# A state-space layer and a mixture-of-experts attention layer on eight cores: first output-projection work moved into the last head, first feed-forward turns moved into the last projection pass

## What was changed

- The buffers of the Wo stage are laid out so that the first of them exist beside attention's: `psG` is attention's `psV`, `o2r` its `v_aug[0]`, `ostk[0]` its weight buffers `wvG`.
- After the first 512-column block of the last head is written, the same queue reads all heads' first block back (`ostk_ld`), before it writes the head's other blocks. TensorE makes the first head's gates three groups of scores before the end; VectorE makes their product ahead of the last block's normalisation. The wait for all blocks moves from the first pass to the second.
- The gates' columns are ordered so that the two halves `j` of a head lie in different groups of 32 rows; the matmuls go through `j` first. The top-2 gating writes them in this order with four operations where it had one.
- In the last pass, tiles 0 to 3 of the feed-forward are read back, turned on TensorE at heads 9, 10, 12 and 14 and copied by ScalarE ahead of the last two normalisations. W1's loads are issued ahead of the stores of tiles 12 and 13, W2's behind the reads of tiles 2 and 3.

```diff
@@ top-2 gating
-            inc(v.tensor_tensor(two(go_tm[:, b * 256:(b + 1) * 256]), half(gsc[:], 128),
-                                half(sg[:], 128), op=OP.mult), "tk")
+            for j in range(2):
...
+                for y in range(2):
+                    last = v.tensor_tensor(o[:, :, y], i2(gsc)[:, :, :, y], i2(sg)[:, :, :, y],
+                                           op=OP.mult)
+            inc(last, "tk")
@@ gates, now ahead of attention's blocks
+    def gates(t, P, h):
+        for r in range(2):
+            for j in range(2):
+                g, c = (h // 8) * 2 + j, (h % 8) * 2 + r
+                if r == 0 and P + h > 0:
+                    wge(t, "om", gix(P, h, j) - 2)
+                last = t.matmul(psG[j][:, r * TP:(r + 1) * TP],
+                                c_sel[32 * g:32 * g + 32, c * 128:(c + 1) * 128],
+                                gvo_f[32 * g:32 * g + 32, P * TP:(P + 1) * TP],
+                                start=True, stop=True)
+                if r == 1:
+                    inc(last, "gg")
@@ attention, the queue's stream
             for qc in range(NQC - 1):
                 o_spill(NQC * h + qc)
+                if h == HH - 1 and qc == 0:
+                    wge(sync, "os0", 16 * (NQC * h // 2 + 1))
+                    for q in range(4):
+                        ostk_ld(sync, 0, 4 * q, 4 * q + 4, f"okp{q}")
@@ attention, TensorE and VectorE
+            if x == NU - 3:
+                wge(t, "vm", 16 * HH)
+                wge(t, "csel", 16)
+                gates(t, 0, 0)
...
+        wge(v, "okp0", 32)
+        wge(v, "av", UPH * (HH - 1))
+        om_dve(v, 0, 0)
         norm(NU // 8 - 1)
@@ the Wo stage, TensorE
-        wge(t, "on", NQC * HH)
...
+        wge(t, "ex", NU)
         for P in range(NP):
             for h in range(HH):
...
+                if P == 1 and h == 0:
+                    wge(t, "on", NQC * HH)
+                if P == NP - 1 and h in TURNS:
+                    turn(t, TURNS.index(h))
@@ the Wo stage, ScalarE
         for i in range(16):
+            if i == 14:
+                wge(s, "om", gix(5, HH - 1, 1))
+                for k in range(4):
+                    evac_tr(s, k)
@@ the Wo stage, the queue's stream
+                if P == NP - 1:
+                    tm_ld(sync, 0)
+                    tm_ld(sync, 1)
+                    for j in range(8):
+                        w_ld(j)
                 for i in (2 * P - 2, 2 * P - 1):
...
+                    aln_st(i)
+        for i in (2, 3):
+            tm_ld(sync, i)
+        for j in range(8, 16):
+            w_ld(j)
         for i in (14, 15):
...
@@ the feed-forward
-        wge(t, "e1", 16)
         wge(t, "om", cnt["om"])
...
-        for i in range(4):
-            turn(i)
...
                 if i >= 2:
                     wge(t, "f1", i - 1)
+                else:
+                    wge(t, "e1", 16)
```

More of the change, by code:

```diff
@@ L998, in _build @@
             for m in range(128):
-                selnp[32 * g + (c // 4) * 8 + 2 * (c % 4) + m // 64, c, m] = 1
+                selnp[32 * g + (c // 2) * 4 + 2 * (c % 2) + m // 64, c, m] = 1
     selpat = nc.inline_tensor(selnp.reshape(128, 16 * 128), name="selpat").ap()
@@ L1302, in q_dve @@
                                 half(sg[:], 0), op=OP.mult), "vf")
-            inc(v.tensor_tensor(two(go_tm[:, b * 256:(b + 1) * 256]), half(gsc[:], 128),
-                                half(sg[:], 128), op=OP.mult), "tk")
+            for j in range(2):
+                o = go_tm[:, b * 256 + j * 128:b * 256 + (j + 1) * 128].rearrange(
+                    "p (x y h e) -> p x y h e", x=2, y=2, h=8)
+                i2 = lambda ap: ap[:, j * 256 + 128:j * 256 + 256].rearrange(
+                    "p (x h y e) -> p x h y e", x=2, h=8, y=2)
+                for y in range(2):
+                    last = v.tensor_tensor(o[:, :, y], i2(gsc)[:, :, :, y], i2(sg)[:, :, :, y],
+                                           op=OP.mult)
+            inc(last, "tk")
         elif nm == "km":
@@ L1380, in _build @@
     attT = [sbh(f"attT{i}", [128, 1024], BF16) for i in range(NATT)]
-    wvG = [sbh(f"wvG{i}", [128, 8 * 512], BF16) for i in range(2)]
+    wvA = sbh("wvA", [128, 16 * 512], BF16)
+    wvG = [wvA[:, i * 4096:(i + 1) * 4096] for i in range(2)]
     ost2 = [sbh(f"ost2_{i}", [64, 512], BF16) for i in range(2)]
@@ L1389, in _build, with om_dve, ostk_ld @@
     mksem("vm", "sc", "ex", "av", "vp", "vv", "rl", "on", "one", "hq0", "hq1")
+    NP, TP = 8, 256
+    WLS = [f"wl{j}" for j in range(16)]
+    mksem("gg", "om", "oa", "e1", "e2", "e3", "e5", "okp0", "okp1", "okp2", "okp3",
+          "ok0", "ok1", "sr0", "sr1", "as0", "as1", "lnc")
+    gix = lambda P, h, j: (P * HH + h) * 2 + j + 1
+    oix = lambda P, h, tl: (P * HH + h) * 2 + tl + 1
+    ostk = [wvA, None]
+    o2r = v_aug[0]
+    psG = psV
+    def gates(t, P, h):
[10 more added lines that the diff above has]
+                    inc(last, "gg")
+    def om_dve(v, P, h):
+        b = P // 2
+        for j in range(2):
+            wge(v, "gg", gix(P, h, j))
+            if P * HH + h >= 2:
+                wge(v, "oa", oix(P, h, 1) - 4)
+            os_ = ostk[b % 2]
+            src = bass.AP(os_[:].tensor, os_[:].offset + h * 512 + (P % 2) * TP,
+                          [os_[:].ap[0], [0, 2], [1, TP]])
+            s0 = ((h % 2) * 4 + 2 * j) * TP
+            inc(v.tensor_tensor(
+                o2r[:, s0:s0 + 2 * TP].rearrange("p (r c) -> p r c", r=2), src,
+                psG[j][:].rearrange("p (r c) -> p r c", r=2), op=OP.mult), "om")
+    def ostk_ld(sync, b, h0, h1, sem):
+        for hf in range(2):
+            dma(sync, sem,
+                ostk[b % 2][64 * hf:64 * hf + 64, h0 * 512:h1 * 512].rearrange(
+                    "p (h c) -> p h c", h=h1 - h0),
+                d_osp[h0:h1, :, b * 512:(b + 1) * 512].rearrange("h p c -> p h c"))
     @block.gpsimd
@@ L1404, in _ @@
                 wge(gp, "sl", 8)
-            dma(gp, f"fw{h % 2}", wvG[h % 2][:].rearrange("p (k c) -> p k c", k=8),
+            dma(gp, f"fw{h % 2}", wvG[h % 2].rearrange("p (k c) -> p k c", k=8),
                 d_wv[h].rearrange("k p c -> p k c"))
@@ L1624, in _build @@
     pso = lambda name, shape, dt: esO.enter_context(nc.psum_tensor(name, list(shape), dt))
-    ostk = [sbo(f"ostk{i}", [128, HH * 512], BF16) for i in range(2)]
-    o2r = sbo("o2r", [128, 8 * TP], BF16)
+    ostk[1] = sbo("ostk1", [128, HH * 512], BF16)
+    sbo("o2r_place", [128, 8 * TP], BF16)
     xO = [sbo(f"xO{i}", [128, D], F32) for i in range(2)]
+    srcrl = [sbo(f"srcrl{i}", [128, D], BF16) for i in range(2)]
+    sbo("ostk_place", [128, HH * 512], BF16)
+    pso("psG_place", [128, 1024], F32)
     g1b = sbo("g1b", [128, D], F32)
     b1b = sbo("b1b", [128, D], F32)
-    srcrl = [sbo(f"srcrl{i}", [128, D], BF16) for i in range(2)]
     alnO = [sbo(f"alnO{i}", [128, D], BF16) for i in range(2)]
@@ L1637, in _build, with tm_ld, turn, evac_tr @@
     psAcc = pso("psAcc", [128, 3 * 1024], F32)
-    psG = [pso(f"psG{j}", [128, 512], F32) for j in range(2)]
-    gix = lambda P, h, j: (P * HH + h) * 2 + j + 1
-    oix = lambda P, h, tl: (P * HH + h) * 2 + tl + 1
+    for new, old in zip(["ttH", "teH", "h1", "hr2", "h2", "f1", "f2", "f3", "f4", "f5", "f6", "fo",
[3 rows of a table added]
+        mksem_after(new, old)
+    AS_DONE = [16 * (i // 2 + 1) for i in range(16)]
+    TURNS = [9, 10, 12, 14]
+    alnT = wvA[:, 0:4096]
+    tmH = [wvA[:, 4096 + i * 1024:5120 + i * 1024] for i in range(2)]
+    psTr = psAcc[:, 1024:1536].bitcast(BF16)
+    def tm_ld(sync, i):
+        if i == 0:
+            wge(sync, "om", gix(5, HH - 1, 1))
+        wge(sync, f"as{i % 2}", AS_DONE[i])
+        if i >= 2:
+            wge(sync, "ttH", i - 1)
+        dma(sync, f"tm{i % 2}", tmH[i % 2], d_asp[i * 128:(i + 1) * 128, :])
+    def turn(t, i):
+        if i == 0:
+            wge(t, "e1", 14)
+        wge(t, f"tm{i % 2}", 16 * (i // 2 + 1))
+        if i >= 1:
+            wge(t, "teH", i)
+        for k in range(8):
+            last = t.transpose(psTr[:, k * 128:(k + 1) * 128],
+                               tmH[i % 2][:, k * 128:(k + 1) * 128], c_id[:])
+        inc(last, "ttH")
+    def evac_tr(s, i):
+        wge(s, "ttH", i + 1)
+        if i >= 4 and i % 4 == 0:
+            wge(s, "h1", 32 * (i // 4))
+        dst = alnT.rearrange("p (k c) -> p k c", k=8)[:, :, (i % 4) * 128:(i % 4 + 1) * 128]
+        inc(s.copy(dst, psTr.rearrange("p (k c) -> p k c", k=8)), "teH")
     o2t = lambda h, pr: o2r[:, ((h % 2) * 4 + pr) * TP:((h % 2) * 4 + pr + 1) * TP]
@@ L1665, in _ @@
                 if h + 1 < HH:
-                    gates(P, h + 1)
+                    gates(t, P, h + 1)
                 elif P + 1 < NP:
-                    gates(P + 1, 0)
+                    gates(t, P + 1, 0)
                 wge(t, "om", gix(P, h, 1))
+                if P == 1 and h == 0:
+                    wge(t, "on", NQC * HH)
```

(63 more changed lines are left out.)

## The program it belongs to

```python
x = x + layernorm(mamba(layernorm(x)))                       # not touched
src = layernorm(x)
gv, go = gate(src, Wsel_v), gate(src, Wsel_o)                # top 2 of 8 experts, 16 heads
v   = einsum('bsd,bhse,hedp->bhsp', src, gv, Wv)
att = softmax(q @ k.T / 8)
o   = einsum('bhst,bhtp->bhsp', att, v)
src2 = einsum('bhsp,bhse,hepd->bsd', o, go, Wo)              # the "Wo" stage
src = ln(src + src2, ln1_g, ln1_b)
src2 = relu(src @ W1 + b1) @ W2 + b2                         # the feed-forward, 4096 wide
x = x + layernorm(ln(src + src2, ln2_g, ln2_b))
```

## Baseline

| what | us or share |
|---|---|
| median of 3 runs (lowest) | 3846.36 (3843.32) |
| the profiled execution, its time | 3847.8 |
| its span (slowest core; all: 3816.0 to 3846.2) | 3846.2 |
| TensorE busy, whole span | 82% |
| VectorE / ScalarE busy, whole span | 62% / 55% |
| 2760 to 2800: TensorE busy, granted clock, DMA share | 12.79 of 40 us, 0.71, 0.82 |
| 2800 to 3292: the same | 486.71 of 492 us, 1.00, 0.14 |
| 3292 to 3366: the same | 37.70 of 74 us, 0.75, 0.82 |
| 3366 to 3780: the same | 406.92 of 414 us, 0.99, 0.15 |

### Its profile

The page is one execution under the profiler, slowest core; times in us unless marked ns, Lnnn a source line. Parts: engine busy times, 40 slices in busy tenths (PEclk is TensorE's granted clock), DMA queues, the critical chain, the costliest instruction groups (busy, mean ns, idle before and its releaser), DMA issues.

```text
span 3846.2 us, 59244 instructions; the slowest of 8 cores (3816.0 to 3846.2 us)
## 1 busy us (share of the span) xinstructions
PE 3142.7 (82%) x16677; PEld 1468.3 (38%) x16992; DVE 2381.1 (62%) x2741; ACT 2132.2 (55%) x3136; POOL 1305.5 (34%) x799
## 2 busy tenths in 40 slices
PE   5777666767767776777699999999789999699997
PEld 2333333333333333333344444444334444244443
DVE  6779998998999899866574444444234444312333
ACT  4677776777777777755366666666600000133432
POOL 1349997887888787750000000000000000000000
PEclk9877897888988998888899999999999999899998
DMA  6522224323332433223657666431431100611111
GB/s 154 61 36 46 43 40 117 118 84 72 106 109 84 73 115 126 80 76 99 85 75 104 87 88 88 60 82 22 142 68 39 33 23 17 204 48 49 61 61 44
DMA packets 152118, 300.01 MB, mean 78 GB/s; under 512 B 16986, under 2 KB 64730, under 8 KB 149756
## 3 DMA queue, kind: packets, MB, share of 16 engines
q1 hardware_dynamic: 127408, 228.03, 21.2%
q0 software_dynamic: 24240, 67.91, 13.3%
q10 hardware_dynamic: 156, 0.27, 0.0%
HBM read 324.39 MB, written 77.40 MB: 104 GB/s over the span
## 4 chain that ended last, share of the span: by engine, by line
PE 57%; DVE 15%; issue 11%; ACT 10%; DMA 3%; SPq 3%; POOL 1%; DVEq 0%; ACTq 0%; POOLq 0%
PE psV L1495 11%; PE psAcc L1679 11%; DVE mid L764 10%; PE psH L1863 6%; PE psS L1509 5%; PE psP L1524 5%; ACT mid L793 5%; PE psH L1876 5%; SPq L196 2%; PE psO L365 2%; PE psXZ L474 2%; PE psXZ L810 2%; PE psG L1657 2%; PE psXZ L566 2%; PE psY L826 1%
## 5 line engine op out<-in xcount | busy, mean ns | idle before, releaser
L764 DVE TENSOR_TENSOR_SCAN mid<-mid,hcol,psXZ 128x512 f16<-128x512 f32 x1024 | 1224.1, 1260 | 150.6 <-PE psXZ L810 68.1
L856 POOL TENSOR_TENSOR mid<-mid,cb_sb 128x1024 f16<-128x1024 f16 x512 | 1082.6, 2124 | 261.3 <-DVE mid L764 225.6
L793 ACT ACTIVATE mid<-mid,c_pk 128x512 f32<-128x512 f32 x1024 | 698.3, 715 | 136.6 <-DVE mid L764 132.8
L810 PE MATMUL psXZ<-dgall,uT 128*128 128x128 bf16 x4096 | 415.9, 231 | 411.3 <-DVE mid L764 390.8
L1571 ACT ACTIVATE attT<-psS 128x1024 bf16<-128x1024 f32 x512 | 521.8, 1023 | 262.2 <-PE psS L1509 257.6
L810 PEld LDWEIGHTS psXZ<-dgall,uT 128*128 128x128 bf16 x4096 | 287.7, 103 | 742.3 <-issue 690.2
L1495 PE MATMUL psV<-wvG,act_a 128*128 128x512 bf16 x1994 | 516.9, 380 | 23.1 <-DVE vgt L1588 19.9
L1588 DVE TENSOR_TENSOR vgt<-psV,gv_tm 128x512 bf16<-128x512 f32 x256 | 176.9, 691 | 402.8 <-PE psV L1495 402.8
L826 PE MATMUL psY<-mid,c_id 128*128 128x512 f16 x1024 | 337.6, 415 | 12.0 <-POOL mid L856 10.5
L1732 DVE TENSOR_TENSOR o2r<-ostk,psG 128x512 bf16<-128x512 bf16 x256 | 164.5, 684 | 290.1 <-PE psG L1657 281.0
L196 POOL DMA_DIRECT2D wvG<-wv x16 | 14.6, 911 | 895.7 <-PE psV L1495 643.1
(11 more groups left out here) (215 smaller groups left out, 3781.5 us busy)
## 6 DMA issues: line engine op xcount, KB each, us to landing
woD<-woutb SPq DMA_DIRECT2D x192, 256.0 KB, 2.8
wzD<-wzb SPq DMA_DIRECT2D x64, 256.0 KB, 2.9
wvG<-wv POOLq DMA_DIRECT2D x16, 1024.0 KB, 12.2
wob<-wo POOLq DMA_DIRECT2D x16, 1024.0 KB, 30.1
woD<-wqkb SPq DMA_DIRECT2D x48, 256.0 KB, 2.6
cb_sb<-xp_d SPq DMA_DIRECT2D x32, 256.0 KB, 11.9
w1b<-w POOLq DMA_DIRECT2D x8, 1024.0 KB, 31.6
w2b<-w POOLq DMA_DIRECT2D x8, 1024.0 KB, 29.1
```

What stands on the lines that cost most here:

```text
L764: inc(v.tensor_tensor_scan(h_band[:, (g % NH) * TW:(g % NH + 1) * TW], daD[g % NDA][:], psX[:, (g % NX) * TW:(g % NX + 1) * TW], hcol[:, c ...
L793: inc(s.activation(daD[g % NDA][:], dtD[di % 2][:], AF.Exp, scale=c_A[:, dc * NN + n: dc * NN + n + 1]), "da")
L810: last = t.matmul(psX[:, o:o + 128], uT[di % 2][:, sb * 128:(sb + 1) * 128], diagB[(tc * 4 + sb) % 8][:, n * 128:(n + 1) * 128], start=Tru ...
L856: inc(gp.tensor_tensor(hcD[p % NHC][:], h_band[:, s0 * TW:(s0 + 2) * TW], cb_sb[:, (p % 8) * 2 * TW:(p % 8 + 1) * 2 * TW], op=OP.mult), "hp")
```

## Expected

TensorE was taken to bound the kernel from attention's end to the tail. First handover 4, second handover 28 and gates 29 sum to 61 us less, so 3785 us; range 3763 to 3820.

## Measured

The kernel now needs 1.5% less time.

The changed kernel takes 0.9852 of the time of the kernel before, with a 95% interval from 0.9831 to 0.9873: some 57 us, or 1.5%, less than the 3846 us before. Two of its five runs took 3785.07 and 3787.8 us (forecast: 3785.0, range 3763 to 3820). In some runs of every kernel here, as in the other three of this one (4100.85 to 4152.04 us), one die or both had a lower clock; such runs, and the cores of such a die, are left out of all comparisons.

What follows compares the result with a forecast made beforehand.

Steps and rivals of the forecast that it cites:

- Gates: Wo stage, four small matmuls per head: two row groups side by side save 0.23 us by 128 steps, about 29 us (0 to 40).
- nearly free: Wo stage: over 2% in all would need 77 us, that is, the gate matmuls costing almost nothing as well.
- Second handover: Between Wo's last matmul and W1's first: 40.6 us of TensorE standing, of which about 28 us gained.
- ScalarE's late start: W1's start: three psum buffers hold some 5 us, ScalarE empties them only after its last normalisation; 9 us of standing left.
- 3.5 for the turns: Last pass of the Wo stage: 3.5 us set aside for turning tiles there.
- First handover: Attention's end to Wo's start: reads start some 3.5 us sooner and gates are ready, about 4 us gained.
- The way to a slower time: Last pass: turns wait behind W1 loads, about 10 us at four heads, W1 waits too: about 3860 us; slower 0.02.

## Review

### Why the prediction was right, and what its terms left out

The forecast was 3785.0 us, 61 us less: 29 from the gates, 28 from the second handover, 4 from the first. Two runs took 3785.07 and 3787.8 us, and the ratio 0.9852 (0.9831 to 0.9873) is some 57 us. The main causes are two of about the same size. Each of the 128 head steps is shorter because the gates' small matmuls lie in two groups of 32 rows: 26.8 us, shown by putting them back alone. And TensorE's standing between Wo's last matmul and W1's first, 39.35 us, is all but gone (0.2 us), while 9.29 us come back at W1's start: 27.3 us net with the turns' cost. That one run lies within 0.1 us of the forecast is luck, since each of the three terms was too large, by 5 us in all.

- **Gates, forecast 29 us, measured 26.8 us: right, slightly too large.** The forecast wanted half of the 0.55 us that four small matmuls cost per head; that would be 0.275 us a step and 35 us in all, but its sum took 0.23 us and 29 us, and gives no reason for the smaller figure. (For 2% it would have needed 45 us from the gates, 0.35 of the 0.55 us, which is less than "nearly free".) The step went from 4.10 to 3.89 us. With the gates back in one row group and their new order kept, the Wo stage was 528.05 us instead of 501.3, and the kernel took 3806.85 to 3827.15 us, all but one run under 3811. The saving per step is 0.209 us, not 0.23. In one group the four start 0.11 to 0.12 us apart; in two groups they start as two pairs, 0.12 us apart, which removes two starts. The time from the last gate's start to the first full-height matmul is 0.20 us in both kernels and is not halved. The Trainium skill ("TensorE: Matmul & The Clock Gate", Part 3: Packing small matmuls) says that matmuls in different row groups run concurrently; the trace agrees, with two starts 3 ns apart. The Trainium skill ("TensorEngine Tiling (Array Packing)", Key Properties) says that changing the tiling mode drains TensorE; the 0.20 us that stay at the change from 32 rows to 128 agree with that, though no run here tells a drain from another cost of the change.

- **Second handover, forecast 28 us, measured 27.3 us: the sum held, and a second cause lies under it.** The forecast was 40.6 us of standing away, 9 back for ScalarE's late start, 3.5 for the turns. Measured: 39.15 us away, 10.0 back, of which 9.29 is TensorE waiting for ScalarE to empty the three psum buffers after its last normalisation (that step of the forecast was right to a few tenths), and 1.8 us for the turns in the last pass (the Wo stage is 501.3 us with them and 499.5 without), half of what the forecast set aside. A turn's eight matmuls take 0.62 us there, at a granted clock of 1.00 (2.4 GHz), and 1.01 us in the gap of the kernel with the turns put back, where the granted clock is 0.50 (1.2 GHz) after TensorE has stood for 18.56 us. The misses in these three figures nearly cancel. What the forecast did not see is that the earlier weight loads alone close a part of the gap. With the turns back at the feed-forward's start and W1's loads left ahead of the stores of tiles 12 and 13, the gap was 29.7 us and not 39.35; with the loads put back as well it was 41.6 us. In the queue's old order W1's first load was issued at 3297.30, behind the stores of two normalised tiles, some 32 us after the first of Wo's slots was free; W2's loads came behind W1's, and a tile read behind those took 10.5 us to land; with W1's loads ahead of the stores and the turns put back it took 2.8 us. So of the 27.3 us putting the turns back alone costs 16.8, and the loads' place is worth the other 10 or so. These shares hold in that order of undoing: once the tiles are read during the pass, their reads at its end are no longer there to be made faster. No run kept the turns in the pass and put the loads back, so what the loads' place is worth in the changed kernel itself is not shown.

- **First handover, forecast 4 us, measured about 2 us: right in mechanism, half given back.** The forecast had the read-back start as soon as the last head's first block lands, and not after its other blocks. It does, and the stretch from attention's last to Wo's first matmul went from 23.15 to 19.45 us. This figure is uncertain: in the five experiments, which leave this part of the change in place, the stretch was 19.3 to 21.2 us, so that the gain before what is given back is 2 to 4 us. Most of what is left of it is the landing of the first block's write, 12.5 us behind Wo's weight loads, which the forecast rightly left in place. But the forecast left out that the last block's normalisation now stands between the first and the second head's products on VectorE and waits for a write issued behind the read-back: head 1's matmuls started at 2799.37, 2.7 us after head 0's were over. With gates and turns put back, so that little else differs in the Wo stage, it was 526.3 us against 524.5 before (cores 4 to 7): about 1.8 us are lost there.

- **The way to a slower time did not come about.** It had the turns stand about 10 us at each of four heads for tiles queued behind W1's loads. TensorE was busy for all of the 494 us from 2800 to 3294: the first two tiles were read ahead of the loads, and the other two had landed by their heads.

Summed: 26.8 + 27.3 + 2 = 56.1 us, which is also the difference of the medians from attention's end to the end (1067.5 and 1011.4 us).

### What to carry to other kernels

Small matmuls that use 32 of the rows cost less when they are spread over row groups, here 0.209 us for each set of four, and the layout of the data decides that; the 0.20 us between the last small and the first full-height matmul stayed. An in-order queue that holds weight loads behind a store of a late result fills the memory path just when the next stage wants its small reads: look at what a queue's next entry waits for, and at how long a small read takes to land (10.5 us against 2.8 here), before putting a gap down to the work in it. When one edit closes a gap in two ways, put back one of them alone; a forecast of the sum can hold with a wrong reason for part of it.

### What had not been expected of the hardware

Matmuls of different row groups do not keep the program's order among themselves. With the four gates issued as two of one group and then two of the other, the first and the third started 7 ns apart and the second and fourth some 0.12 us later; by the semaphore marks of their records this was so in all 968 sets of four that the records of the Wo stage have whole. So the Wo stage took 501.6 us, as with the alternating order (501.3 us). The Trainium skill ("TensorE: Matmul & The Clock Gate", Part 3: Packing small matmuls) says that matmuls are strictly in order in start and end; across row groups this trace does not agree, and the measurement decides.

A 256 KB read behind 1 MB weight loads took 10.2 to 10.5 us from its issue to the turn that waited for it, and 2.8 us when the loads had gone through.
